# Nine expert slots of the first batch run while the last half is gated and scattered, and the weight pieces are split by the end of attention

## What was changed

The order of the work around the passage from attention to experts is changed:

- The 24 weight pieces are split in attention slots 48 to 66 (before: 19 of them in slots 59 to 73 and five behind), in a new order, through six staging buffers in place of eight, each as soon as the region under it is free (`vals`, `valx`, `wo_s` are laid out anew for that). VectorE computes every low part; GpSimd's three go to it.
- Nine tiles of 128 rows are certain to be full after the first batch (halves 0 and 1). Their experts and rows are computed in slots 49 and 50, and they become expert slots 0 to 8. The other 30 slots are numbered from the counts of all halves, less those tiles.
- The attention's loop ends with unit 63's projection. The last half's normalizing, gating, placing and scattering are interleaved by hand with expert slots 0 to 8 in each engine's program; the first 12 slots are unrolled.
- From unit 58 GpSimd normalizes all four heads of `probs` (ScalarE did two); the gating steps of half 2 come one or two slots earlier.
- The last half's gate weights are computed behind the last slot.

```diff
 Q_AHEAD = 6
...
 def ring_entries():
...
 RING = ring_entries()
 assert max(map(len, RING.values())) <= 2
-ORDER = [e for k in sorted(RING) for e in RING[k]]
-ENTRIES = len(ORDER)
+AFTER_UNITS = [("lt", HALVES - 1, 0), ("lt", HALVES - 1, 1), ("lg", HALVES - 1, 0), ("rk", HALVES - 1, 0)]
+ORDER = [e for k in sorted(RING) for e in RING[k]] + AFTER_UNITS
 NTH = {e: n for n, e in enumerate(ORDER)}
 ROPED = [e for e in ORDER if e[0] in "qk"]
 SPLIT = [e for e in ORDER if e[0] == "ln"]
@@ -94,20 +113,37 @@
...
-X_ORDER = [0, 1, 2, 3, 4, 5, 6, 8, 10, 11, 12, 7, 9] + list(range(13, 3 * NX))
-SPLIT_X = {59: [0], 60: [1], 61: [2], 62: [3], 63: [4], 64: [5, 6], 65: [7, 8], 66: [9, 10], 68: [11],
-           69: [12], 70: [13, 14], 73: [15, 16, 17, 18]}
-SPLIT_HI = {**SPLIT_X, 68: [11, 12], 69: [13, 14], 70: [15, 16], 73: [17, 18]}
-LATE_X = 19
-POOL_X = [12, 14, 17]
-VECTOR_X = [n for n in range(3 * NX) if n not in POOL_X]
-assert sorted(X_ORDER) == list(range(3 * NX)) and sum(SPLIT_X.values(), []) == list(range(LATE_X))
-ACT_HEADS = 2
+PIECES = [(4, 0, 48), (5, 1, 50), (19, 0, 53), (6, 1, 55), (10, 0, 56), (14, 1, 57), (20, 0, 58), (0, 1, 58),
+          (1, 2, 59), (2, 3, 59), (3, 4, 60), (11, 5, 60), (15, 0, 61), (7, 1, 61), (18, 2, 61), (21, 3, 62),
+          (12, 4, 62), (16, 5, 63), (8, 2, 63), (22, 3, 64), (23, 0, 64), (13, 1, 66), (17, 4, 66), (9, 5, 66)]
+NPIECES = len(PIECES)
+assert sorted(m for m, _, _ in PIECES) == list(range(3 * NX))
+PIECES_AT = {k: [n for n, (_, _, slot) in enumerate(PIECES) if slot == k] for k in range(UNITS + 3)}
+def stage_use(n):
+    b = PIECES[n][1]
+    return b, [i for i in range(n + 1) if PIECES[i][1] == b]
+EARLY = (TOPK * 2 * HALF * P - NX * (P - 1) + P - 1) // P
+assert EARLY * P <= 2 * TOPK * HALF * P - NX * (P - 1) + P - 1
+REST = SLOTS - EARLY
+UNROLLED = 12
+NO_Q_FROM = UNITS - Q_AHEAD
+def act_heads(k):
+    return 2 if k < NO_Q_FROM else 0
 ROPE_IN = 16 * 5
 SMALL_IN = 16 * 11
...
+        def piece_free(m):
+            if m < 4:
+                return s_ring_filled, NTH[("q", UNITS - 1, 0)] + 1
+            if m < 6:
+                return s_ring_filled, NTH[("k", HALVES - 1, 3)] + 1
+            if m < 10:
+                return s_projected, PER_HALF * (HALVES - 1) + HALF * (m - 5)
+            if m < 18:
+                return s_att_ps, PER_HALF * (HALVES - 1) + HALF * ((m - 10) % 4 + 1)
+            if m == 18:
+                return s_ring_freed, NTH[("q", UNITS - 1, 0)] + 1
+            return s_scored, PER_HALF * (HALVES - 1) + HALF * min(m - 18, 4)
...
@@ -464,40 +527,31 @@
...
-            sp.wait_ge(s_ring_filled, NTH[("q", UNITS - 1, 0)] + 1)
+            sp.wait_ge(s_ring_filled, NTH[("ln", HALVES - 1, 1)] + 1)
...
-                if n >= NST:
-                    before, value = split_done(n - NST)
-                    sp.wait_ge(before, value)
-                elif n == 4:
+                b, uses = stage_use(n)
+                if len(uses) > 1:
+                    sp.wait_ge(s_expert_lo, uses[-2] + 1)
+                elif b in (2, 3):
+                    sp.wait_ge(s_ring_filled, NTH[("q", UNITS - 1, 0)] + 1)
+                elif b in (4, 5):
...
+                             src).then_inc(s_stage_in[b], 16)
+            for n in range(NPIECES):
                 load_expert(n)
             sp.dma_start(routed[UNUSED_ROW:UNUSED_ROW + P, :], pad[:, :]).then_inc(s_pads_written, 16)
-            sp.wait_ge(s_rows_ready, 1)
-            for e in range(NX):
-                row = nc.sync.value_load(counts_i[0:1, e:e + 1], min_val=0, max_val=ROWS - P)
-                sp.dma_start(routed[bass.ds(row, P), :], pad[:, :]).then_inc(s_pads_written, 16)
-            sp.wait_ge(s_routed_rows, HALVES * TOPK * HALF * 16)
-            sp.wait_ge(s_pads_written, 16 * (NX + 1))
-            sp.wait_ge(s_slots_ready, 1)
-            sp.wait_ge(s_expert_lo, len(VECTOR_X) - 4)
             def load_slot(i, a, first):
                 row = nc.sync.value_load(slot_ri[0:1, bass.ds(i * 4 + a, 1)] if not isinstance(i, int)
@@ -506,9 +560,23 @@
                     sp.wait_ge(s_y_written[a % 2], (i * 2 + a // 2 - 1) * 16)
                 sp.dma_start(x_rows[:, a, :], routed[bass.ds(row, P), :]).then_inc(s_slot_in[a], 16)
-            for a in range(4):
-                load_slot(0, a, True)
-            with sp.Fori(1, SLOTS // 4) as i:
+            sp.wait_ge(s_expert_lo, max(n for n in range(NPIECES) if PIECES[n][1] in (2, 3)) + 1)
+            sp.wait_ge(s_routed_rows, 2 * TOPK * HALF * 16)
+            sp.wait_ge(s_early_ready, 1)
+            for s in range(EARLY - 2):
+                load_slot(s // 4, s % 4, s < 4)
+            sp.wait_ge(s_rows_ready, 1)
+            for e in range(NX):
+                row = nc.sync.value_load(counts_i[0:1, e:e + 1], min_val=0, max_val=ROWS - P)
+                sp.dma_start(routed[bass.ds(row, P), :], pad[:, :]).then_inc(s_pads_written, 16)
+            for s in range(EARLY - 2, EARLY):
+                load_slot(s // 4, s % 4, False)
+            sp.wait_ge(s_routed_rows, HALVES * TOPK * HALF * 16)
+            sp.wait_ge(s_pads_written, 16 * (NX + 1))
+            sp.wait_ge(s_slots_ready, 1)
+            for s in range(EARLY, UNROLLED):
+                load_slot(s // 4, s % 4, False)
+            with sp.Fori(UNROLLED // 4, SLOTS // 4) as i:
                 for a in range(4):
                     load_slot(i, a, False)
...
                 n = NTH[e]
-                bank = ring[n % 2]
-                if n >= 2:
+                bank = bank_of(e)
+                if e in AFTER_UNITS:
+                    pe.wait_ge(s_ring_freed, n)
+                elif n >= 2:
...
-            pe.wait_ge(s_expert_lo, len(VECTOR_X))
-            pe.wait_ge(s_expert_lo_pool, len(POOL_X))
-            pe.wait_ge(s_slots_ready, 1)
+            pe.wait_ge(s_ring_freed, len(ORDER) - len(AFTER_UNITS))
             x_ps, it_ps, d_ps = ring[0], t_ps, o_ps
             x_ps_h = x_ps[:, :].bitcast(f16)
@@ -730,7 +799,11 @@
                 pe.wait_ge(s_xT_done, s + 1)
                 if not early:
                     pe.wait_ge(s_inner_done, s - 1)
+                if early and a == 0:
+                    pe.wait_ge(s_expert_lo, NPIECES)
                 for w, (bank, done) in enumerate(((score[a % 2], s_up_ps), (y_ps[a % 2], s_gate_ps))):
+                    if early and w == 1:
+                        pe.wait_ge(s_y_taken, 2 * (HALVES - 1) + 1 + a)
                     for c in range(EC):
                         last = three(bank[:, :], lambda q: xT[:, a % 2, (2 * q + c) * P:(2 * q + c + 1) * P],
                                      lambda q: region[:, bass.ds(e * PER_X + ((2 * w + q) * EC + c) * INNER, INNER)],
@@ -767,9 +840,28 @@
                     inner_t(s - 1, a - 1, head and a == 1)
                 up(s, a, head and a < 2)
-            for a in range(4):
-                slot(0, a, True)
-            with pe.Fori(1, SLOTS // 4) as i:
+            last_lt0, last_lt1, last_lg, last_rk = AFTER_UNITS
+            pe.wait_ge(s_early_ready, 1)
+            slot(0, 0, True)
+            slot(0, 1, True)
+            entry(last_lt0)
+            rows_t(2, 0, 2, False)
+            down(0, 0, True)
+            entry(last_lt1)
+            inner_t(1, 1, False)
+            up(2, 2, False)
+            rows_t(3, 0, 3, False)
+            entry(last_lg)
+            down(1, 1, False)
+            inner_t(2, 2, False)
+            up(3, 3, False)
+            slot(1, 0, False)
+            entry(last_rk)
+            for s in range(5, UNROLLED):
+                if s == EARLY:
+                    pe.wait_ge(s_slots_ready, 1)
+                slot(s // 4, s % 4, False)
+            with pe.Fori(UNROLLED // 4, SLOTS // 4) as i:
                 for a in range(4):
                     slot(i, a, False)
...
@@ -892,22 +975,35 @@
                     if h:
                         act.wait_ge(s_routed_rows, h * 128)
                     A(pay[:, :, 0:E], xn[:, :, :], ACT.Copy).then_inc(s_pay_hi, 1)
-                    if h == HALVES - 1:
-                        A(pay_again[:, :, 0:E], xn[:, :, :], ACT.Copy).then_inc(s_pay_hi, 1)
...
-                split_expert(n)
+            LAST = HALVES - 1
+            def copy_rows():
+                act.wait_ge(s_h2_done, LAST + 1)
+                act.wait_ge(s_routed_rows, LAST * 128)
+                A(pay[:, :, 0:E], xn[:, :, :], ACT.Copy).then_inc(s_pay_hi, 1)
+                A(pay_again[:, :, 0:E], xn[:, :, :], ACT.Copy).then_inc(s_pay_hi, 1)
+            def cap():
+                act.wait_ge(s_ring_freed, NTH[("lg", LAST, 0)] + 1)
+                A(capped[:, :, :], logit[:, :, :], ACT.Tanh, scale=1 / SOFTCAP).then_inc(s_capped_s, 1)
+            def exponentials():
+                act.wait_ge(s_shifted_s, LAST + 1)
+                A(eg[:, :, :], shifted[:, :, :], ACT.Exp, scale=SOFTCAP).then_inc(s_gate_exp, 1)
             def inner_hi(s, a, early):
...
+            slot(0, 0, True)
```

(181 more changed lines are left out.)

179 lines of the change are left out of this document (79 added, 100 removed).

## The computation

```python
h = _layernorm(x) * (1 + ca) + sa
x = x + ga * attn(h)       # 16 query heads, 4 key/value heads of 128, rope, each token sees 64 back
h = _layernorm(x) * (1 + cb) + sb
x = x + gb * ffn(h)
# ffn, on x = h.reshape(2048, 256):
logits = 30.0 * jnp.tanh(x @ w_gate / 30.0)
probs = softmax(logits); _, idx = top_k(probs, 2)
weights = probs * one_hot(idx, 8).sum(-2)
for e in range(8):
    hid = silu(x @ w1[e]) * (x @ w3[e])
    out = out + hid @ w2[e] * weights[:, e:e + 1]
```

## The kernel as it stood

| what | value |
|---|---|
| median of 3 runs | 725.4 us (725.31 to 727.37) |
| the profiled execution's own time | 723.53 us |
| its span in the profile | 721.7 us |
| TensorE (PE) matmul busy | 589.9 us, 82% of the span |
| VectorE (DVE) / ScalarE (ACT) / GpSimd (POOL) busy | 433.6 / 434.9 / 359.7 us |
| granted TensorE clock, mean of the span | 0.936 of full speed |

### Its profile

One profiled execution on the slowest core, in us unless ns is written; L12 is line 12 of the kernel. 1 busy time (PEld: TensorE's weight loads), 2 busy tenths in 40 slices (PEclk: granted clock), 3 DMA queues, 4 the chain that ended last, 5 costly groups with the idle time before them and its releaser, 6 DMA issues.

```text
span 721.7 us, 12756 instructions
## 1 busy us (share of the span) xinstructions
PE 589.9 (82%) x3828; PEld 419.3 (58%) x3861; DVE 433.6 (60%) x801; ACT 434.9 (60%) x1127; POOL 359.7 (50%) x336
## 2 busy tenths in 40 slices
PE   3948899999999999999998975204999999999900
PEld 2415677787776766777776863202666666666600
DVE  5675657666767788657767479883333333333345
ACT  2647778998797987888896877530223323233231
POOL 1286667876576687577895415751122212222223
PEclk9979999999999999999999999556999999999965
DMA  8730020000100010200010626522111111111173
GB/s 324 241 81 0 1 59 1 2 1 1 37 16 2 1 45 16 59 1 1 16 46 1 217 104 226 188 96 81 42 49 50 51 58 46 57 55 47 37 221 128
DMA packets 34417, 48.87 MB, mean 68 GB/s; under 512 B 5181, under 2 KB 26047, under 8 KB 33728
## 3 DMA queue, kind: packets, MB, share of 16 engines
q1 hardware_dynamic: 30960, 39.85, 17.9%
q0 software_dynamic: 3408, 8.41, 3.3%
HBM read 32.63 MB, written 12.60 MB: 63 GB/s over the span
## 4 chain that ended last, share of the span: by engine, by line
PE 64%; DVE 16%; issue 5%; ACT 5%; POOL 3%; DMA 3%; SPq 2%; POOLq 0%; ACTq 0%; DVEq 0%
PE y L692 8%; PE score L651 6%; PE o_ps L674 6%; PE ring L536 4%; PE ring L537 4%; PE ring L538 4%; ACT exps L861 3%; PE score L536 3%; PE t_ps L662 3%; PE o_ps L536 2%; PE t_ps L745 2%; PE score L537 2%; PE score L538 2%; PE o_ps L537 2%; PE o_ps L538 2%
## 5 line engine op out<-in xcount | busy, mean ns | idle before, releaser
L861 ACT ACTIVATE exps<-score,neg_max 128x128 f32<-128x128 f32 x256 | 90.6, 366 | 65.4 <-DVE neg_max L1184 65.1
L1382 POOL TENSOR_TENSOR zrot<-zrot,sin_s 128x512 f32<-128x512 f32 x80 | 104.9, 1314 | 40.4 <-ACT zrot L838 39.4
L1421 POOL DMA_INDIRECT results<-q_s,hT x39 | 38.4, 985 | 160.0 <-ACT q_s L922 160.0
L692 PE MATMUL y<-region,att 128*128 128x256 f16 x768 | 95.4, 275 | 1.8 <-DVE att L1203 1.8
L1373 POOL TENSOR_TENSOR probs<-exps,inv_sum 128x256 f32<-128x256 f32 x64 | 51.4, 804 | 80.0 <-DVE inv_sum L1212 80.0
L692 PEld LDWEIGHTS y<-region,att 128*128 128x128 f16 x768 | 75.7, 99 | 19.1 <-DVE att L1203 2.0
L916 ACT ACTIVATE q_s<-t_ps 128x512 f16<-128x512 f32 x39 | 23.3, 597 | 102.5 <-PE t_ps L745 102.4
L674 PE MATMUL o_ps<-pT,region 128*128 128x256 f32 x256 | 68.0, 389 | 13.7 <-DVE att L1203 13.4
L1085 DVE SCALAR_TENSOR_TENSOR arot<-ring,bias_c,region 128x512 f32<-128x512 f32 x80 | 59.3, 746 | 31.4 <-ACT zrot L838 31.0
L536 PE MATMUL ring<-hT,region 128*128 128x512 f16 x160 | 61.8, 386 | 16.8 <-DVE arot L1085 11.1
L1368 POOL TENSOR_TENSOR q_s<-arot,zrot 128x512 f32<-128x512 f32 x49 | 62.7, 1281 | 25.0 <-issue 8.1
(11 more groups left out here) (193 smaller groups left out, 1343.2 us busy)
## 6 DMA issues: line engine op xcount, KB each, us to landing
hT<-routed SPq DMA_DIRECT2D x39, 128.5 KB, 2.0
region<-results SPq DMA_DIRECT2D x16, 256.0 KB, 5.8
region<-region SPq DMA_DIRECT2D x6, 512.0 KB, 5.5
stage<-in_w SPq DMA_DIRECT2D x6, 512.0 KB, 3.9
hT<-in_w SPq DMA_DIRECT2D x6, 512.0 KB, 4.8
arot<-in_w SPq DMA_DIRECT2D x6, 512.0 KB, 3.5
q_s<-in_w SPq DMA_DIRECT2D x6, 512.0 KB, 4.1
x_s<-in_x SPq DMA_DIRECT2D x4, 512.0 KB, 6.9
```

The source lines that it names most:

```text
L692: last = mm(cols, att[:, k % 2, sa, n, :], wo_s[:, sw, g * HG + n, :], start=(g == 0 and n == 0 and i == 0 and u % 2 == 0), stop=(g == 3 a ...
L861: last = A(exps[:, k % 2, j, :], score[k % 2][:, j * P:(j + 1) * P], ACT.Exp, bias=neg_max[:, k % 2, j:j + 1], accum_out=row_sum[:, k % 2, ...
L1382: Q.tensor_tensor(z, z, sin_s[:, half * 512:(half + 1) * 512], ALU.mult).then_inc(s_turned, 1)
```

## Measured

New time over old: 0.9841, so faster.

| what | before | after |
|---|---|---|
| median of 4 runs | 725.55 us (725.31 to 727.37) | 714.18 us (713.46 to 715.64) |
| ratio after / before | | 0.9841, 95% interval 0.9818 to 0.9863 |
| the profiled execution's own time, its span | 723.53 us, 721.7 us | 713.46 us, 711.6 us |
| TensorE matmul busy | 589.9 us, 82% | 601.1 us, 84% |

The account below looks back on a forecast made before the run. A chain of dependent steps, no engine, bounds the passage. Attention to near 460 us, 5 us wait, 58 us for nine slots (523), 140 for thirty (663), 35 for the end: span near 698, time 701; 8 in 10 between 690 and 713.

Parts of the forecast that it names:

- No engine bounds the kernel there: Passage from attention to experts: a chain of dependent steps bounds it; TensorE idle 450 to 460 us, slot 0 at 496.26 us.
- The pieces stretch the attention by 12 us: Attention units: about 17 more pieces split there, 1.04 us each on ScalarE, 1.23 on VectorE; end 12 us later, near 460.
- Slot 0 must wait some 5 us for the last pieces: Between attention and expert slots: slot 0 must await the last three pieces, some 5 us.
- The two terms: Ahead of slot 0: attention ends 12 us later, near 460 us, then some 5 us wait for the last three pieces.
- The first term: Attention: about 17 more pieces split within the units make it end 12 us later, near 460 us.
- the second: Start of slot 0: it awaits the last three pieces, some 5 us.
- Nine slots take 58 us: Slots 0 to 8: 42 + 16 us, sharing VectorE and with four more PE entries; last half's rows just arrived.
- The other 30 slots take 140 us: Expert slots from slot 9, near 523 us: 30 slots take 140 us, to 663; a steady slot takes 4.66 us.

## Review

### Why the prediction missed: the direction held, the gain was half

The time fell as forecast, but by 11.4 us instead of 24 (714.18 us against 701, above a range that ended at 713). **The main cause of the measured outcome: closing a hole of 48 us (from 49.35 us between the starts of the attention's last projection and of slot 0 to 1.32) was paid for with 20.6 us of longer attention and 17.9 us of longer slots 0 to 10, which leaves 9.5 us at slot 10; in the attention the largest cost is VectorE's low parts of the weight pieces, without which it is 14.4 us shorter from unit 48 on (good to some 3 us).** With these alone cut to 32 of 1024 columns (and the expert slots multiplying by one fixed stretch of weights) the attention ended at 452.58 us instead of 468.98, and the kernel took 693.79 us.

Two steps of the prediction failed. The last 30 expert slots, of which the change left all but the first as they were (from slot 10 to the last result 143.0 us before, 142.7 after), were priced too low, 140 us instead of 149.7: that is 9.7 of the 13.6 us by which the span was missed. And the stretch of the attention was put down to ScalarE and to the pieces alone, 12 us instead of 20.6.

- *No engine bounds the kernel there, a chain of dependent steps does; TensorE is idle until slot 0 at 496.26 us.* Right. After the change slot 0 stands right behind the last projection.
- *The pieces stretch the attention by 12 us, since early ones meet a ScalarE that is busy 17.55 of 20 us.* This step failed in its reason, and left out a cost: the attention ended 20.6 us later, 19.0 of them behind VectorE's row maximum of unit 48 (a unit is one step of the attention; the first piece is split in unit 48). ScalarE's high parts cost nothing visible once the low ones were gone: with them whole and VectorE's parts cut, the attention ended at 452.58 us, with both cut at 453.03. VectorE was the limit, although it was busy only 94.16 of the 122 us from 345 to 467 us: its row maximum stands on the loop from unit to unit (scores, row maximum, exponentials, reciprocal, probabilities), and each low part, 1.22 us, stands between a reciprocal and the next row maximum on the same engine. The sum had counted 17 more pieces within the units; on VectorE it was eleven more, 22 low parts ahead of the attention's end instead of 11, and what these eleven cost by themselves was not measured. Left out was the early slots' table: the units 49 to 51, in which it is computed, took 23.3 us instead of 16.0, and still 21.2 with the low parts cut; with the table written as constants they took 19.3, though the attention then ended only 1.3 us earlier. Whether another order would have been cheaper stays open: with the low parts moved behind the next reciprocal the kernel took 715.97 us, no less than 714.18, but there the low parts themselves took 39.5 us instead of 29.4.
- *Slot 0 must wait some 5 us for the last pieces.* The rows of slot 0 came at once, but its first product waited 3.93 us for VectorE's copy of them, behind the last low parts and the residual. The two terms together put slot 0 at 465 us; it started at 468.82. The first term's shortfall was thus partly covered by the second, since the wait came behind slot 0's start.
- *Nine slots take 58 us, by which time the last half's rows have just arrived.* Right in sum, 58.9 us from slot 0 to slot 9, and partly by luck, since these contain the wait of 3.93 us that the prediction had counted ahead of slot 0. One part of it the prediction didn't name: the eight pad writes, about 1 us each in the DMA queue (8.1 us), held slot 7's rows back; with the pads written ahead of time the nine slots took 55.2 us and the kernel 710.78. The rest was not taken apart; it holds the last half's gating on VectorE and four more TensorE entries.
- *The other 30 slots take 140 us.* This step failed, the largest slip of the sum: 149.7 us from slot 9 (527.71) to the end of the last result (677.38). 30 x 4.66 takes one period of a slot, shorter than the mean, for all of them, and leaves out that the last slot needs more than a period to drain. The trace before had both: from slot 10 to slot 38 it ran 4.74 us a slot, and 10.1 us passed from slot 38's start to the last result, 147.6 us from slot 9 on. The prediction even noted 190 us against 39 x 4.66 = 182 and didn't carry the difference. The other 2 us are slot 9 itself, 6.95 us long after the change.
- The ledger of the miss in the span (711.6 against 698): 3.8 us at slot 0, 0.9 in slots 0 to 9, 9.7 from there to the last result, and 0.8 back at the end.

The Trainium skill's page "Perfetto Trace Analysis" (section "Optimizing Scalar/DVE Operations") says that where VectorE is saturated, moving work to ScalarE can make sense. The trace goes further in one respect: VectorE's low parts cost some 14 us here at a busy share of 77%; that they stand on the engine which closes the loop is the reading that fits. No run moved the low parts to ScalarE, so what that would give wasn't tried.

### What to carry to other kernels

Work that is moved under a running loop is priced on the engine whose step closes the loop from iteration to iteration, not on the engine with the highest busy share: look which wait ends last ahead of that step, and count the added operations there at a good part of their length (here 22 low parts, cut from 1.22 to 0.19 us each, gave back 14.4 of some 23 us). An engine that is far from busy all the time can still be the limit. When a pipeline's remaining part is priced, take the measured distance from its start to its last result in the trace before, not the count times one short period. DMA issues are work of the queue: eight writes of 128 rows took 8 to 9 us of it, whether their addresses were read from memory or constants. Moving them behind the next loads only changed which load waited; writing them during the attention saved 3.4 us.

### What the runs showed of the hardware that was not expected

A short wait can cost TensorE more than its own length. After the 2.48 us wait for slot 7's rows (513.95 us) its matmuls stand, from 515.2 us on, 0.21 us apart where they stood 0.11 us apart before; the granted clock of that stretch is the lower of its two levels (1.2 GHz), by the mean of these 3 us, while the engine was busy throughout:

```profile
515.00:518.00 3.00, 3.00 (x17) 2.41 (x17) 0.00 (x0) 0.00 (x0) 0.00 (x0) 0.52 0.28 91
```

The same is seen in slot 0's second half behind the wait of 3.93 us, and behind slot 9's 1.32 us: slot 9 took 6.95 us against some 4.74 of a steady one. But not every such wait does it: in the run with the early slots' table written as constants slot 0 has the same wait of 3.93 us, the granted clock from 474 to 478 us is 1.00 (0.57 in the changed kernel), and slot 0 takes 6.92 us instead of 8.42.

VectorE's low part of a piece takes 1.22 us in the median, before and after the change. The Trainium skill's page "VectorE: DVE Perf Modes" (section on the TRN2 errata) gives (N + 151)/0.96 ns for a float32 sum of two tensors, 1224 ns at N = 1024. The trace agrees: 1231 ns in the mean of 11, from 345 to 467 us, for an operation that also scales and writes float16:

```profile
L1138 DVE SCALAR_TENSOR_TENSOR region<-stage,region 128x1024 f16<-128x1024 f32 x11 | 13.4, 1231 | 9.4 <-ACT region L908 9.4
```

Single low parts took much longer, each time while GpSimd worked beside them: 3.08 and 3.14 us in the kernel before, at 467.13 and 470.13 us, and 4.65 us where they were moved behind the next reciprocal. What lengthened them was not tested.
